# Fewer semaphore waits in every stage, another order of VectorE's work in the read-back, and five one-hot buffers in the last stage

### What does this kernel compute?

```python
def _L0_gnn_ref(feat, src, dst, iw, ow, ...):
    h = (feat - mean) * rsqrt(var + EPS) * gamma + beta
    feat_in = h @ W_in + b_in
    feat_out = h @ W_out + b_out
    a_in = segment_sum(feat_in[src] * iw[:, None], dst, num_segments=N)
    a_out = segment_sum(feat_out[dst] * ow[:, None], src, num_segments=N)
    xi = concatenate((a_in, a_out), axis=1) @ W_x2i + b_x2i
    hh = h @ W_h2h
    ...                                  # a gate of sigmoid and tanh
    return new_gate + input_gate * (h - new_gate)

x = layernorm(x + L0(x, src, dst, edge_weight, edge_weight_n2))
x = layernorm(x + L1(x, edge_weight, src, dst))   # standardise, segment_sum(w * x[src], dst), @ weight + bias
```

### What was edited?

Waits that a later or an earlier wait implies are left out. In the write-out stage ScalarE waits for VectorE's copy (`out_carried`) in place of the scatter (`sent`), GpSimd no longer waits for that copy, and `add_weights` moves between the product and the sum of VectorE's weighed one-hot. In the read-back, VectorE makes the next group's one-hot ahead of the present group's add, and the two halves of a pair's add are set apart by other work. In the last stage five buffers of one-hots are used in place of six, so that VectorE works four parts ahead and not five. ScalarE's two copies in `keep` change places.

```diff
-LAST_HOTS = 6
+LAST_HOTS = 5
...
                 pool.wait_ge(S["out_msg"], g + 1)
-                pool.wait_ge(S["out_carried"], g + 1)
                 scatter(g % RING, of_group(slot, g))
...
                 act.wait_ge(S["out_mm"], g + 1)
-                need(act, S[f"sent{s}"], i * 16 * CPG)
+                act.wait_ge(S["out_carried"], g + 1)
...
                 for u in range(2):
 
+                    nc.scalar.activation(back_units[:, bass.ds(to[u], 1), :, :].rearrange("p o j k -> p (o j) k"),
+                                         pair[:, k, 2 * u:2 * u + 2, D + 1:D + 3], ACT.Copy)
                     need(act, S["back_kept"], 2 * q + u)
                     nc.scalar.activation(back_ids[:, bass.ds(units[u], 1), :].rearrange("p o j -> p (o j)"),
-                                         pair[:, k, 2 * u:2 * u + 2, D + 3], ACT.Copy)
-                    nc.scalar.activation(back_units[:, bass.ds(to[u], 1), :, :].rearrange("p o j k -> p (o j) k"),
-                                         pair[:, k, 2 * u:2 * u + 2, D + 1:D + 3], ACT.Copy).then_inc(S["back_kept"], 1)
+                                         pair[:, k, 2 * u:2 * u + 2, D + 3], ACT.Copy).then_inc(S["back_kept"], 1)
...
                 pe.wait_ge(S["in_scaled"], g + 1)
                 pe.wait_ge(S["in_hot"], g + 1)
-                need(pe, S["in_added"], g - 1)
...
                         pe.wait_ge(S["w_hot"], g + 1)
-                        need(pe, S["w_added"], g - 1)
...
                     pe.wait_ge(S["second_landed"], rows)
-                    need(pe, S["second_added"], g - LAST_SUMS + 1)
...
-            def hot_in(g, s, numbers):
+            def hot_in(g, s, numbers, added=None):
 
-                need(dve, S["in_mm"], g - 1)
+                if added:
+                    dve.wait_ge(S["back_added"], added)
+                else:
+                    need(dve, S["in_added"], g - 1)
...
             def add_in(g, s, low):
 
                 dve.wait_ge(S["in_mm"], g + 1)
-                need(dve, S["in_added"], g)
...
             def out_hots(...):
                 dve.wait_ge(S["places_spread"], g + 1)
-                need(dve, S["out_mm"], 2 if isinstance(i, int) and g == 2 else g - 1)
...
-                need(dve, S["w_hot"], g - 1)
...
                                 ALU.mult).then_inc(S["w_chain"], 1)
+                if s == 2:
+                    add_weights(i, 0)
+                elif s == 0 and not first:
+                    add_weights(i - 1, 2)
                 dve.wait_ge(S["w_chain"], 2 * g + 2)
-                need(dve, S["w_mm"], g - 1)
...
             def hot_back(q, k):
 
                 dve.wait_ge(S["back_rel"], q + 1)
-                need(dve, S["back_mm"], 2 * (q - RING + 1))
...
-            def add_back(q, k, u, w):
+            def add_back(q, k, u, w, own):
 
                 dve.wait_ge(S["back_mm"], 2 * q + u + 1)
-                need(dve, S["back_added"], 2 * q + u)
+                if own:
+                    need(dve, S["back_added"], 2 * q + u)
...
             def both(g):
-                before, now, after = (pairs_of(n) for n in (g - 1, g, g + 1))
-                ahead = g == RING * FIRST
-                if len(now) > 1 and not ahead:
+                behind, before, now, after = (pairs_of(n) for n in (g - 2, g - 1, g, g + 1))
+                two = len(now) > 1 and g > RING * FIRST
+                if before:
+                    add_half(before[0], 0, own=len(behind) > 1)
+                if g + 1 < NG_PLAIN:
+                    hot_in(g + 1, (g + 1) % RING, iota_ps, added=2 * before[0] + 1 if before else None)
+                if before:
+                    add_half(before[0], 1, own=g + 1 == NG_PLAIN)
+                if two:
                     rel_pair(now[1])
-                for n in range(2):
-                    if n < len(before):
-                        add_pair(before[n])
-                    if n == 0 and len(now) > 1 and not ahead:
-                        hot_pair(now[1])
+                    hot_pair(now[1])
+                if len(before) > 1:
+                    add_half(before[1], 0, own=not two)
+                if after:
+                    rel_pair(after[0])
                 if g % 2 == 0:
                     in_lows[:] = two_lows(g // RING, g % RING)
                 add_in(g, g % RING, in_lows[g % 2])
                 if after:
-                    rel_pair(after[0])
-                if g + 1 < NG_PLAIN:
-                    hot_in(g + 1, (g + 1) % RING, iota_ps)
-                if after:
                     hot_pair(after[0])
+                if len(before) > 1:
+                    add_half(before[1], 1, own=not after)
```

More of the change, by code:

```diff
@@ L569, in _ @@
                         pool.wait_ge(S["out_msg"], RING * i + s + 1)
-                        pool.wait_ge(S["out_carried"], RING * i + s + 1)
                         pool.sem_inc(S["may"], 1)
@@ L1564, in in_end @@
             def in_end(hi):
+                dve.wait_ge(S["in_added"], hi * RING - 1)
                 add_in(hi * RING - 1, RING - 1, two_lows(hi - 1, 2)[1])
@@ L1747, in add_weights, with out_hots @@
                 for k in range(2):
-                    need(dve, S["w_added"], g + k)
+                    if k:
+                        dve.wait_ge(S["w_added"], g + k)
                     o = in_w_row[:, bass.ds(lows[k], P)]
                     V.tensor_tensor(o, o, ps[4][0:1, k * P:(k + 1) * P], ALU.add).then_inc(S["w_added"], 1)
-            def out_hots(i, s, numbers=numbers_out, hots=None):
+            def out_hots(i, s, numbers=numbers_out, hots=None, first=False):
                 g, h = RING * i + s, s % 2
                 dve.wait_ge(S["places_spread"], g + 1)
-                need(dve, S["out_mm"], 2 if isinstance(i, int) and g == 2 else g - 1)
                 spread = ps[5] if hots is None else ps[6]
                 V.tensor_scalar(hot_flat(h) if hots is None else hots, spread[:, :], pcol[:, :], None, ALU.is_equal).then_inc(S["out_hot"], 1)
-                need(dve, S["w_hot"], g - 1)
                 V.tensor_tensor(hot_w[:, h, :, :], numbers.rearrange("p (o n) -> p o n", o=1).broadcast_to([P, CPG, P]),
@@ L1780, in out_turn @@
                     if not (isinstance(i, int) and i == 0 and s < 2):
[L1781 to L1785, removed]
+                        out_hots(i, s, first=first)
                     if s == 0 and tiles:
@@ L1808, in last_in_turn @@
                 scale_product(1)
-                out_hots(0, 0, iota[:, :], hot_ahead)
+                out_hots(0, 0, iota[:, :], hot_ahead, first=True)
                 lows = two_lows(FIRST - 1, 0)
@@ L1908, in both, with add_half @@
                 if after:
-                    rel_pair(after[0])
-                if g + 1 < NG_PLAIN:
-                    hot_in(g + 1, (g + 1) % RING, iota_ps)
-                if after:
                     hot_pair(after[0])
+                if len(before) > 1:
+                    add_half(before[1], 1, own=not after)
             four, in_lows = [], []
-            def add_pair(q):
-                if q % 2 == 0:
+            def add_half(q, u, own):
+                if q % 2 == 0 and u == 0:
                     four[:] = windows(q // 2, range(4))
-                for u in range(2):
-                    add_back(q, q % RING, u, four[2 * (q % 2) + u])
+                add_back(q, q % RING, u, four[2 * (q % 2) + u], own)
             def hot_pair(q):
@@ L1948, in _ @@
             for q in pairs_of(NG_PLAIN - 1):
-                add_pair(q)
+                for u in range(2):
+                    add_half(q, u, own=True)
             with dve.If(general):
```

### What did one profiled run look like?

The page is one execution under the profiler, slowest core; times in us unless marked ns, Lnnn a source line. Parts: engine busy times, 40 slices in busy tenths (PEclk is TensorE's granted clock), DMA queues, the critical chain, the costliest instruction groups (busy, mean ns, idle before and its releaser), DMA issues.

```text
span 3497.2 us, 47684 instructions
## 1 busy us (share of the span) xinstructions
PE 2562.6 (73%) x10701; PEld 1866.4 (53%) x10701; DVE 2307.5 (66%) x4510; ACT 1063.8 (30%) x3137; POOL 2592.0 (74%) x2706
## 2 busy tenths in 40 slices
PE   5676776666766666669999999995676666566677
PEld 4555544444444444458888888443444444444465
DVE  8977977776767766757777777785444454454455
ACT  3343333333333333335555555561000000000022
POOL 6777777777777777777777776676777777777775
PEclk8888888898888888889999999997988887777898
DMA  5553344444444444468888888453333333333343
GB/s 166 156 150 118 106 155 151 156 156 157 152 154 152 157 155 151 141 223 287 293 287 288 290 293 268 145 178 119 102 101 101 101 102 99 101 101 100 106 130 119
DMA packets 275040, 565.29 MB, mean 162 GB/s; under 512 B 55583, under 2 KB 121110, under 8 KB 274771
## 3 DMA queue, kind: packets, MB, share of 16 engines
q0 software_dynamic: 119808, 329.02, 30.1%
q1 hardware_dynamic: 146304, 223.88, 19.6%
q10 hardware_dynamic: 8660, 9.41, 0.8%
HBM read 419.19 MB, written 142.88 MB: 161 GB/s over the span
## 4 chain that ended last, share of the span: by engine, by line
POOL 45%; PE 23%; issue 20%; DMA 5%; DVE 4%; ACT 1%; DVEq 1%; SPq 0%; POOLq 0%; ACTq 0%
POOL arena L619 24%; POOL messages L547 13%; PE ps L1140 11%; POOL arena L541 8%; PE ps L952 6%; DMA messages<-arena 3%; PE ps L1072 2%; PE ps L1173 2%; DMA arena<-messages 1%; ACT arena L729 1%; PE ps L1101 1%; DVE ps L2002 1%; DVE ps L2001 1%; DVE arena L1758 0%; DVE arena L1771 0%
## 5 line engine op out<-in xcount | busy, mean ns | idle before, releaser
L619 POOL DMA_INDIRECT arena<-x_table,wh x832 | 835.1, 1004 | 263.8 <-issue 253.1
L547 POOL DMA_INDIRECT messages<-arena x832 | 822.5, 989 | 262.9 <-issue 228.4
L541 POOL DMA_INDIRECT arena<-in_x,arena x832 | 791.2, 951 | 289.0 <-issue 234.8
L1211 PE MATMUL ps<-arena 128*128 x2048 | 620.8, 461 | 389.8 <-SPq L495 389.5
L1211 PEld LDWEIGHTS ps<-arena 128*128 128x128 f32 x2048 | 451.7, 229 | 565.4 <-issue 495.1
L952 PE MATMUL ps<-arena 128*128 128x128 f32 x3328 | 459.3, 297 | 140.7 <-ACT arena L665 88.5
L952 PEld LDWEIGHTS ps<-arena 128*128 128x128 f32 x3328 | 436.1, 209 | 211.5 <-ACT arena L665 146.1
L729 ACT ACTIVATE arena<-ps,arena 128x256 f32<-128x256 f32 x832 | 325.8, 474 | 692.1 <-PE ps L1072 581.9
L1072 PE MATMUL ps<-arena 128*128 128x256 f32 x1664 | 480.9, 442 | 5.8 <-issue 3.7
L2174 DVE TENSOR_TENSOR node_a<-node_a,ps 128x256 f32 x256 | 107.5, 420 | 527.0 <-PE ps L1211 525.4
L665 ACT ACTIVATE arena<-arena 128x256 f32<-128x256 f32 x832 | 352.6, 494 | 224.6 <-DMA arena<-in_x,arena 224.4
(11 more groups left out here) (280 smaller groups left out, 3244.4 us busy)
## 6 DMA issues: line engine op xcount, KB each, us to landing
arena<-messages SPq DMA_DIRECT2D x464, 260.0 KB
arena<-in_x SPq DMA_DIRECT2D x304, 128.0 KB, 2.8
gate_rows<-arena SPq DMA_DIRECT2D x49, 384.0 KB, 2.8
arena<-gate_rows SPq DMA_DIRECT2D x49, 384.0 KB, 2.9
arena<-in_x,arena POOLq DMA_INDIRECT x832
messages<-arena POOLq DMA_INDIRECT x832, 2.6
arena<-x_table,wh POOLq DMA_INDIRECT x832, 2.8
arena<-in_x SPq DMA_DIRECT2D x48, 256.0 KB, 2.8
```

The costliest lines, as they stand in the source:

```text
L541: nc.gpsimd.indirect_dma_start(out=big[:, s, j, 0:D], out_offset=None, in_=x, in_offset=bass.IndirectOffsetOnAxis(ap=ids[:, j:j + 1], axis ...
L547: nc.gpsimd.indirect_dma_start(out=messages, out_offset=bass.IndirectOffsetOnAxis(ap=ids[:, j:j + 1], axis=0), in_=big[:, s, j, :], in_off ...
L619: nc.gpsimd.indirect_dma_start(out=last_rows[:, (g + 1) % LAST_ROWS, j * D:(j + 1) * D], out_offset=None, in_=x1_table, in_offset=bass.Ind ...
L1211: last = nc.tensor.matmul(ps[g % LAST_SUMS][:, 0:D], last_hot[h][:, j, :], last_rows[:, bass.ds(k, 1), j * D:(j + 1) * D].rearrange("p o d ...
```

### What were the times without the change?

| | before |
|---|---|
| median of 3 runs (lowest to highest) | 3498.15 us (3495.06 to 3500.25) |
| the profiled execution's own time | 3498.9 us |
| its span | 3497.2 us |
| PE (TensorE matmul) busy | 2562.6 us, 73% |
| POOL (GpSimd) busy | 2592.0 us, 74% |
| DVE (VectorE) busy | 2307.5 us, 66% |
| ACT (ScalarE) busy | 1063.8 us, 30% |
| the chain that ended last | POOL 45%, PE 23%, issue 20%, DMA 5%, DVE 4% |
| granted TensorE clock, 1600 to 2120 us (read-back) | 1.00 |

### What did the forecast say?

It took TensorE and GpSimd as nearly level in the read-back, and GpSimd as pacing the write-out and last stage. 3498 - 14 (29 gained, 15 given back) + 2 = 3486 us, 8 times in 10 between 3466 and 3506 us.

### What happened to the run time?

Run time went up by 0.6%.

The changed kernel took 3523.13 us (median of 10 runs, 3514.0 to 3533.48) against 3499.63 us for the kernel before in the same comparison (10 runs, 3495.06 to 3510.84). The ratio is 1.006, with a 95% interval of 1.0043 to 1.0077: 0.6% slower. The profiled execution of the changed kernel took 3530.55 us, with a span of 3528.8 us.

The account below looks back on a forecast made before the run.

Parts of the forecast that it names:

- The read-back decides, and the other stages give or cost about 2 us: Whole kernel: only the read-back has time to give, net 14 us; write-out at most 2 us, last stage 0 us.
- The 2 us that the sum added for the first stage: First stage: 2 us added for a VectorE operation that now waits for its predecessor.
- Late loads would give back 0.15 us in each of 104 full groups, 15 us: Read-back: `rel_pair` ahead of the last half-add delays the PSUM bank when loads land late; estimated loss 15 us.
- The prediction's slower case: Read-back: late loads cost each full group about 0.4 us, 42 us against 29 us gained, about 3511 us; chance 0.21.
- The bubble of the old order: Read-back: 1.19 us lost per one-pair group behind a full one (9.97 against 8.78 us); 24 groups, at most 29 us.
- the whole bound: Read-back: the at most 29 us, 24 x 1.19, that making the one-hot a pair earlier removes.
- The bubble comes from making the group's one-hot only after the previous group's add: Read-back: the late one-hot has one pair of matmuls to hide behind, read as the cause of the lost 1.19 us.
- GpSimd's floor of 631 us: Read-back: bound on the other engine, 512 gathers at 1.23 us, (791.2 + 234.8) / 832, make 631 us.

### Why was the prediction wrong?

The prediction said 3486 us, faster by 0.4%; the kernel took 3523 us, slower by 0.6%. The main cause is one place in VectorE's program. In the read-back (the stage that gathers groups 80 to 207 and loads the message pairs), the wait for a message load (`rel_pair` of the pair after next) was moved ahead of the last half-add of the previous group, and that half-add frees the PSUM bank for TensorE's next matmuls. VectorE runs in program order, so the bank waits for the load. With only that half-add moved ahead of `rel_pair`, everything else of the change in place, the kernel took 3476.9 us in place of 3523 us, the waits of TensorE's weight loads for half-adds fell from 58.2 to 0.8 us, and the read-back from 686.0 to 640.1 us.

- *The read-back decides, and the other stages give or cost about 2 us.* Right. With VectorE's order in the read-back put back and all else changed, the kernel took 3505.0 us beside 3505.3 us for the kernel before. The 2 us that the sum added for the first stage came from no row; the time to the first scatter grew by 0.9 us. GpSimd paces the write-out and the last stage as it did: 1081.9 us against 1080.3 us, and 1089.1 us against 1087.3 us.
- *Late loads would give back 0.15 us in each of 104 full groups, 15 us.* This is the step that failed: the mechanism was right, its size was not, and the 0.15 us came from no row. The floor of the read-back is GpSimd's 512 gathers at 1.25 us, 640 us, and with the half-add ahead of the load's wait it took 640.1 us. The changed kernel took 686.0 us, 46 us more; spread over 104 full groups that is 0.44 us each, three times the term. In one turn of the changed kernel's trace a load lands 5.9 us after its buffer's last matmul (1715.01 to 1720.95 us), VectorE's work up to the bank's release takes another 2.0 us, and TensorE has 6.1 us of matmuls in between, not 7.9. The kernel before had already shown such a landing, 6.5 us after the matmul that ended at 2084.36 us, in its chain that ended last:

```profile
2085.81 5.04 DMA arena<-messages
```

The prediction's slower case (0.4 us, 42 us in all) was this case, and it stood at a chance of 0.21. The stall does not recur in every group: TensorE's weight loads waited so 59 times, 2.9 us at the longest. The loads in the chain took 3.2 to 5.2 us; why some turns were spared was not measured. About 3 of the 46 us are TensorE's clock, granted at 0.66 over 4 us after a stall of 2.47 us, and likewise slower matmuls after one of 2.00 us.
- *The bubble of the old order goes, at most 29 us.* It goes: the changed kernel shows no more waits ahead of the gathered groups' matmuls. But the sum booked the whole bound, and there were 20 us to gain, as the read-back of the kernel before took 660.1 us and GpSimd's gathers allow no less than 640. 46 us lost less 20 us gained are the 26 us measured.
- *The bubble comes from making the group's one-hot only after the previous group's add.* Not borne out. With the one-hot made after that add again, the load's wait last and the half-adds still set apart, the read-back took 640.2 us, and the kernel 3478.8 us. The trace of the kernel before leaves two causes, the load's wait ahead of the one-hot and the half-adds that wait for one another: of 27.0 us of gaps ahead of the gathered groups' weight loads, 6.6 us follow a turn of VectorE with a wait for a load, and 20.4 us one with none, in which half-adds waited for one another about 1 us. Which of the two made the bubble stays open.
- *GpSimd's floor of 631 us.* 9 us too low: the issue time was divided over all gathers, while a gather that waited for something else also needs its issue time. 1.25 us per gather in a stretch without waits is the figure, and 512 of them give the 640 us measured.

The load's time does not follow its bytes here: with half of each row loaded, a load in the chain took 3.7 us on average in place of 4.2, and the kernel 3522 us. The page "DMA: Bandwidth & Descriptors" of the Trainium skill, section "Why small descriptors are slow (HBM only)", says that each packet has a fixed overhead; this trace agrees in kind, with 0.73 of the DMA engines' time spent on 192 GB/s in that run against 0.89 on 291 GB/s in the kernel before.

TensorE's busy share hid the room in this stage: from 1600 to 2100 us it was 488.6 of 500 us, 98%, in the kernel before and 499.6 of 500 us with the half-add first, while the matmuls done in that stretch rose by 4%, from 2962 to 3080. The Trainium skill, "Perfetto Trace Analysis", section "Identifying the Most-Contended Engine", says that matmul busy share is no good measure of how close one is to the peak; these two rows agree.

### What carries over to other kernels?

In an engine whose program runs in order, as VectorE's does in this kernel, a wait for a load is a wait for everything behind it. Put what frees a PSUM bank or feeds the next matmuls ahead of that wait, and the work on the load last; VectorE's total wait for loads may then stay high (74.8 us here) at no cost. When an order is changed, add up the loop from a buffer's end through the load to the bank that TensorE needs, and set it against the matmuls that lie between. Here one turn of the changed kernel gives 7.9 us against 6.1 us, and the 6.5 us in which a load landed in the kernel before were a warning.

### What did the runs show of the hardware?

With nothing else to wait for, GpSimd's gathers of 128 rows followed one another every 1.25 us (0.95 us busy, 0.30 us issue), and 512 of them took 640 us in the three kernels in which TensorE did not hold them up. After a gap of 2.47 us in the changed kernel TensorE's granted clock was 0.66 over 4 us, and 16 matmuls took 3.25 us in place of 1.95.

Halving the columns of a load from 260 to 130 floats halved the bytes but nearly doubled the packets (50628 to 93358 in 500 us), and the DMA engines' share fell only from 0.89 to 0.73, where the rate fell from 291 to 192 GB/s. SyncE's issue of one such load rose from 333 to 543 ns. And with no bank withheld the core moved 302 GB/s at a DMA share of 0.93 from 1600 to 2100 us, so the 291 GB/s of the kernel before was no limit of the memory.
